# The experts' second bias moved from the combination into the last product of each unit

**Profiler page.** How to read it: one execution, slowest core, us unless ns; L and a number is a source line. 1 busy time by engine, 2 the same in 40 slices (tenths; PEclk the granted TensorE clock), 3 DMA queues, 4 the chain that set the end, 5 groups by cost and what they waited for, 6 DMA issues and landing times. The chain is left out here.

```text
span 2828.0 us, 26866 instructions
## 1 busy us (share of the span) xinstructions
PE 1957.3 (69%) x7430; PEld 1312.3 (46%) x7430; DVE 1368.5 (48%) x2596; ACT 891.4 (32%) x1939; POOL 1525.9 (54%) x1568
## 2 busy tenths in 40 slices
PE   5487877876756756757447488888888879785235
PEld 4354444444434434435336255655555556454223
DVE  6354434455655655656568322324424245245468
ACT  3423434443333432442415122231222213123124
POOL 2466666556556556656630566666666657660410
PEclk8788989887888977888775698998989989898555
DMA  5622323234334333433528512121212212215544
GB/s 177 231 85 81 92 84 90 80 108 141 104 100 131 120 98 113 134 102 94 173 62 279 185 35 48 35 67 35 67 34 48 55 47 54 50 35 177 154 127 162
DMA packets 197801, 289.22 MB, mean 102 GB/s; under 512 B 43782, under 2 KB 148323, under 8 KB 196386
## 3 DMA queue, kind: packets, MB, share of 16 engines
q0 software_dynamic: 63792, 121.66, 16.6%
q1 hardware_dynamic: 95458, 121.11, 12.9%
q10 hardware_dynamic: 38416, 44.96, 4.8%
HBM read 201.81 MB, written 85.80 MB: 102 GB/s over the span
## 5 line engine op out<-in xcount | busy, mean ns | idle before, releaser
L804 POOL DMA_INDIRECT ag_msg<-xn_tab,step_src x832 | 820.2, 986 | 522.6 <-PE ag_ps L1058 262.9
L1740 POOL DMA_INDIRECT edge_rows<-hx_d,gat_src x656 | 633.3, 965 | 351.4 <-issue 191.5
L1058 PE MATMUL ag_ps<-ag_msg,ag_hot 128*128 128x257 f32 x1664 | 504.1, 443 | 149.1 <-issue 70.3
L825 DVE TENSOR_TENSOR acc<-acc,ag_ps 128x257 f32 x832 | 351.7, 423 | 493.2 <-remote 171.3
L1928 PE MATMUL ex_psY<-co_rows 128*128 128x256 f32 x1568 | 408.5, 422 | 146.4 <-ACT co_rows L1982 68.7
L1058 PEld LDWEIGHTS ag_ps<-ag_msg,ag_hot 128*128 128x128 f32 x1664 | 332.1, 216 | 317.2 <-issue 141.1
L1928 PEld LDWEIGHTS ex_psY<-co_rows 128*128 128x128 f32 x1568 | 329.0, 213 | 223.7 <-ACT co_rows L1982 77.1
L1854 DVE TENSOR_TENSOR hi_one_low<-hi_numbers,hi_low 128x2048 bf16<-128x2048 f32 x64 | 146.4, 2288 | 522.9 <-remote 411.7
L1916 PE MATMUL ex_psF<-co_rows 128*128 128x448 f32 x896 | 359.4, 558 | 52.3 <-DMA ex_b<-in_b_dram 25.1
L1231 ACT ACTIVATE gat_self<-iota_row,step_nloc 128x128 f32<-128x128 f32 x832 | 263.2, 389 | 379.7 <-issue 229.1
L1916 PEld LDWEIGHTS ex_psF<-co_rows 128*128 128x128 f32 x896 | 172.9, 196 | 221.8 <-issue 166.7
(11 more groups left out here) (372 smaller groups left out, 2030.8 us busy)
## 6 DMA issues: line engine op xcount, KB each, us to landing
y_d<-co_rows ACTq DMA_DIRECT2D x28, 896.0 KB
co_rows<-y_d SPq DMA_DIRECT2D x28, 896.0 KB, 9.4
ag_msg<-xn_tab,step_src POOLq DMA_INDIRECT x832
xnT<-base_d SPq DMA_DIRECT2D x7, 1792.0 KB
edge_rows<-hx_d,gat_src POOLq DMA_INDIRECT x656
base_d<-xnT ACTq DMA_DIRECT2D x7, 1024.0 KB
sums_d<-edge_rows SPq DMA_DIRECT2D x5, 1344.0 KB
xg<-in_x_dram SPq DMA_DIRECT2D x7, 896.0 KB, 5.7
```

The costliest lines, as they stand in the source:

```text
L804: pool.indirect_dma_start(msg[:, q, u, 0:D], None, c.xn_tab, bass.IndirectOffsetOnAxis(ap=t.idx[:, at:at + 1], axis=0)).then_inc(s_g[q], 16)
L825: V.tensor_tensor(own, own, bank[u % BANKS][:, 0:ROWW], ALU.add).then_inc(s_acc, 1)
L1058: nc.tensor.matmul(bank[u % BANKS][:, 0:ROWW], hot[:, k, u, :], msg[:, k, u, :], start=True, stop=True).then_inc(s_mm, 1)
L1740: pool.indirect_dma_start(G[:, j % RING, w, :], None, c.hx_d, bass.IndirectOffsetOnAxis(ap=plan.idx[:, at + w:at + w + 1], axis=0)).then_i ...
```

**Timings so far.**

| what | value |
| --- | --- |
| median of 3 runs | 2799.16 us (2789.19 to 2806.39) |
| profiled execution, its own time | 2830.06 us |
| span of the profiled execution | 2828.0 us |
| mean granted clock of TensorE in it | 0.819 |
| TensorE busy, whole span | 1957.3 us (69%) |
| VectorE busy | 1368.5 us (48%) |
| ScalarE busy | 891.4 us (32%) |
| GpSimd busy | 1525.9 us (54%) |
| TensorE busy from 1650 to 2560 us | 747.3 of 910 us |
| VectorE busy from 2760 to 2828 us | 60.8 of 68 us |

**Computes.**

```python
# x: 6250 nodes x 256; 4 experts, hidden width 512, each node takes its two best-scored experts
scores = layernorm(gat(x) + b_gat, gamma, beta).reshape(M, HEADS, 4).mean(1)
topk_s, topk_i = top_k(scores, 2)
w = softmax(topk_s)
for ei in range(4):
    g = where(topk_i == ei, w, 0.0).sum(-1)
    hh = gelu(x @ W1[ei] + b1[ei])
    out = out + g[..., None] * (hh @ W2[ei] + b2[ei])
return x + out
```

**Modification.** The bias b2 is loaded once to three partitions at the start of the experts and split by VectorE into three bf16 parts, one to a partition. Each unit of the second layer gets a fifth product, of a matrix of ones (3 x 128, bf16) and the three parts (3 x 256, bf16), in the same accumulation. The combination loses the load of b2, the turning of the gates (TensorE, then a copy by ScalarE), the product with b2 and the addition from PSUM.

```diff
--- before.py
+++ after.py
@@ -1641,6 +1641,14 @@
             "in", "one", "hist", "sums", "hot", "hotp", "hotT"))
         sums_v = c.sums_d.rearrange("(p w) r -> p w r", p=P)
 
+        B = EXPERTS * D
+        b2, b2_rest = (one_low[0:3].rearrange("p a b c -> p (a b c)").bitcast(F32)[:, i * B:(i + 1) * B] for i in range(2))
+        b2_parts = one_high[0:3].rearrange("p a b c -> p (a b c)").bitcast(F32)[:, 0:B]
+        b2_near = one_high[0:3].rearrange("p a b c -> p (a b c)")[:, 2 * B:3 * B]
+        b2_of = sb("ex_b2_of", [3, 3])
+        b2_thirds = sb("ex_b2_thirds", [3, EXPERTS, D], BF16)
+        all_one = sb("ex_all_one", [3, P], BF16)
+        s_b2, s_b2_in = c.sem("ex_b2"), c.sem("ex_b2_in")
         lent = [x[:].rearrange("p e t d -> p (e t d)") for x in early]
         at = EXPERTS * KC * HID
         w1 = lent[0][:, 0:at].rearrange("p (e k n) -> p e k n", e=EXPERTS, k=KC)
@@ -1663,6 +1671,7 @@
             @block.sync
             def _(sp):
                 wide = sp.value_load(plan.width[0:1, 0:1], min_val=0, max_val=1)
+                sp.dma_start(b2, a["b2"].rearrange("(o e) d -> o (e d)", o=1).to_broadcast([3, EXPERTS * D])).then_inc(s_b2_in, 16)
                 sp.dma_start(hdst, a["gat_dst"]).then_inc(s_hin, 16)
                 sp.dma_start(hsrc, a["gat_src"]).then_inc(s_hin, 16)
                 sp.dma_start(yT, c.x2nT_d[:, :, 0:GN]).then_inc(s_yT, 16)
@@ -1806,6 +1815,24 @@
                     v.drain()
                     V.tensor_copy(plan.sums[:], G[:, j % RING, n - 1, 0:NV]).then_inc(s_done, 1)
 
+                V.memset(all_one[:], 1.0)
+                for k in range(3):
+                    V.tensor_scalar(b2_of[:, k:k + 1], c.iota_colf[0:3], float(k), None, ALU.is_equal)
+                v.wait_ge(s_b2_in, 16)
+                for k in range(3):
+                    v.drain()
+                    V.tensor_copy(b2_near, b2)
+                    v.drain()
+                    V.tensor_copy(b2_rest, b2_near)
+                    v.drain()
+                    V.tensor_tensor(b2, b2, b2_rest, ALU.subtract)
+                    if k == 0:
+                        V.tensor_scalar(b2_parts, b2_rest, b2_of[:, 0:1], None, ALU.mult)
+                    else:
+                        V.scalar_tensor_tensor(b2_parts, b2_rest, b2_of[:, k:k + 1], b2_parts, ALU.mult, ALU.add)
+                v.drain()
+                V.tensor_copy(b2_thirds[:].rearrange("p e d -> p (e d)"), b2_parts).then_inc(s_b2, 1)
+
                 V.tensor_tensor(keep[:], plan.dst[:, 1:W + 1], plan.dst[:, 0:W], ALU.is_equal)
                 V.memset(plan.top[:], -BIG)
                 V.memset(plan.sums[:], 0.0)
@@ -1925,9 +1952,11 @@
 
                         pe.wait_ge(s_yc, n + YB if u == 0 else n + 1)
                         for k in range(HC):
-                            last = nc.tensor.matmul(bank[:, 0:D], hh[:, k].rearrange("p a b -> p (a b)")[:, u * P:(u + 1) * P],
-                                                    w2[:, e, k, :], start=(k == 0), stop=(k == HC - 1))
-                        last.then_inc(s_s, 1)
+                            nc.tensor.matmul(bank[:, 0:D], hh[:, k].rearrange("p a b -> p (a b)")[:, u * P:(u + 1) * P],
+                                             w2[:, e, k, :], start=(k == 0), stop=False)
+                        if (g, e, u) == (0, 0, 0):
+                            pe.wait_ge(s_b2, 1)
+                        nc.tensor.matmul(bank[:, 0:D], all_one[:], b2_thirds[:, e, :], start=False, stop=True).then_inc(s_s, 1)
 
                 def hist(k):
                     pe.wait_ge(s_one, k + 1)
@@ -2052,11 +2081,8 @@
         widths = (HEADS, NV)
 
         buf = early + [sb(f"co_rows{i}", [P, EXPERTS + 1, GT, D]) for i in range(len(early), NB)]
-        gT = hot[0:EXPERTS, 0:GT, :].rearrange("p t l -> p (t l)")
-        b2 = sb("co_b2", [EXPERTS, D])
-        ps_gT = ps("co_ps_gT", [P, 1024])
-        ps_b = ps("co_ps_b", [P, 2048])
-        s_gTp, s_gT, s_bias, s_term, s_sum = (c.sem("co_" + n) for n in ("gTp", "gT", "bias", "term", "sum"))
+        ps_b = ps("co_ps_b", [P, 512])
+        s_term, s_sum = (c.sem("co_" + n) for n in ("term", "sum"))
         s_out = [c.sem(f"co_out{i}") for i in range(NB)]
         out_v = out.rearrange("(t p) d -> p t d", p=P)
 
@@ -2072,7 +2098,6 @@
         with nc.Block() as block:
             @block.sync
             def _(sp):
-                sp.dma_start(b2[:], a["b2"]).then_inc(s_in, 16)
                 for i, name in enumerate(("b_gat", "gamma", "beta")):
                     sp.dma_start(par[:, i, :], a[name].to_broadcast([P, HE])).then_inc(s_in, 16)
                 for g in range(len(early), GROUPS):
@@ -2105,30 +2130,11 @@
                     if t in (FIRST - 1, TILES - 1):
                         last.then_inc(s_sel, 1)
 
-                pe.wait_ge(s_in, 64)
-                for g in range(GROUPS):
-
-                    pe.wait_ge(s_exp_in, 4 if g < CUT else 7)
-                    if g:
-                        pe.wait_ge(s_gT, g)
-                    for u in range(GT):
-                        last = nc.tensor.transpose(ps_gT[0:EXPERTS, u * P:(u + 1) * P], gates[:, g * GT + u, :], c.ident[:])
-                    last.then_inc(s_gTp, 1)
-                    pe.wait_ge(s_gT, g + 1)
-                    if g:
-                        pe.wait_ge(s_sum, g)
-                    for u in range(GT):
-                        last = nc.tensor.matmul(ps_b[:, u * D:(u + 1) * D], gT[:, u * P:(u + 1) * P], b2[:], start=True, stop=True)
-                    last.then_inc(s_bias, 1)
-
             @block.scalar
             def _(act):
                 act.wait_ge(s_exp_in, 1)
                 nc.scalar.activation(scale[:], scale[:], ACT.Exp).then_inc(s_exp, 1)
 
-                def turned_gates(g):
-                    act.wait_ge(s_gTp, g + 1)
-                    nc.scalar.copy(gT, ps_gT[0:EXPERTS, 0:GN]).then_inc(s_gT, 1)
                 def terms(g):
 
                     b = buf[g % NB]
@@ -2153,7 +2159,6 @@
                     nc.scalar.activation(score[:, T], score[:, T], ACT.Exp).then_inc(s_exp, 1)
                     groups = range(CUT) if i == 0 else range(CUT, GROUPS)
                     for g in groups:
-                        turned_gates(g)
                         terms(g)
                         if g > groups[0]:
                             store(g - 1)
@@ -2225,7 +2230,7 @@
                 V.memset(rank[:, :, 0], 0.0)
                 for e in range(1, EXPERTS):
                     V.memset(rank[:, :, e], float(e))
-                v.wait_ge(s_in, 64)
+                v.wait_ge(s_in, 48)
                 V.tensor_scalar(par[:, 1:3, :], par[:, 1:3, :], 1.0 / HEADS, None, ALU.mult)
                 v.drain()
                 V.tensor_reduce(beta[:], par[:, 2, :].rearrange("p (h e) -> p e h", h=HEADS), AX_X, ALU.add)
@@ -2337,10 +2342,10 @@
                         v.drain()
                     for e in range(BY_ACT):
                         v.wait_ge(s_term, BY_ACT * g + e + 1)
-                        V.tensor_tensor(rows[EXPERTS], rows[EXPERTS], rows[e], ALU.add)
-                        v.drain()
-                    v.wait_ge(s_bias, g + 1)
-                    V.tensor_tensor(rows[EXPERTS], rows[EXPERTS], ps_b[:, 0:GT * D], ALU.add).then_inc(s_sum, 1)
+                        if e:
+                            v.drain()
+                        last = V.tensor_tensor(rows[EXPERTS], rows[EXPERTS], rows[e], ALU.add)
+                    last.then_inc(s_sum, 1)
 
                 gates_of(0)
                 for g in range(CUT):
```

**Estimate beforehand.** TensorE was taken to set the pace in the experts, VectorE in the combination. 2799 us plus 27 us of added products minus 19 us saved gave 2807 us, range 2789 to 2830 us, with chance 0.79 of within 1%.

**Effect.** About level: a run takes 0.41% more time than it did.

The changed kernel takes 2820.19 us (median of 35 runs, 2799.08 to 2841.11) against 2808.99 us for the kernel before on the same chips (35 runs): a ratio of 1.0041, interval 1.0023 to 1.0059, some 11 us slower (6 to 17 us). The profiled execution spans 2818.8 us. The profiled execution before was a slow one (2830 us where the median is 2809), but its experts and its combination took what they take in fast executions of kernels that leave the stage as it was or nearly so: 990.6 against 991.9 us and 117.3 against 118.0 us.

What follows compares the result with a forecast made beforehand.

Steps and rivals of the forecast that it cites:

- 27 us added in the experts: Experts' second layer: one bf16 product of 256 columns in each of 196 units, 0.137 us each, at most 43 us.
- The saving: Combination: seven groups lose VectorE's bias addition, 15 us; ScalarE no longer waits for turned gates, 4 us; together 19 us.
- The price of one added product: Experts' second layer: 0.137 us by columns from a 98-column bf16 pass of 0.053 us; upper bound 0.22 us.
- No slack in which the new product could hide, so it reaches the end in full.: Experts' phase: TensorE almost never free, seven units in 12.35 us without gap, so all added TensorE time lengthens the kernel.
- The splitting of the bias on VectorE: Before the first one-hot block: about 13 operations of some 1 us, mostly before TensorE needs that block; 0 to 3 us.
- The strongest way to the other side: Experts: bf16 pass hides under neighbouring weight loads, 0.053 us each, 10 us in all; combination still gives 19 us: 2790 us.

**Why the prediction was right, and what was wrong in it.**

The forecast was 2807 us, "within 1%", as a balance of 27 us added in the experts and 19 us saved in the combination, +8 us on a time before of 2799 us. Measured were 2820 us against 2809 us, +11 us or 0.4%, and the range held it. The main cause of the outcome: the experts take 25.4 us more and the combination 18.6 us less by the profile. With the experts' part of the change alone the kernel was 35 us slower (24 to 46), with the combination's part alone 29 us faster (17 to 40). The saving was foreseen rightly. That 27 us stood close to the 25 us is luck: two errors in it cancelled, a price per product three times too low and the assumption that all of it reaches the end.

- The saving. VectorE's addition of the bias in seven groups at 2.1 us, and ScalarE's wait for the turned gates in the first group at 4 us, made 19 us. Right in mechanism and size: the stretch from the first use of the gates went from 117.3 to 98.7 us, a group from 12.0 to 9.9 us.
- The price of one added product. Taken as 0.137 us, by columns from a bf16 pass of 98, with a whole f32 pass of 0.22 us as upper bound. Wrong, and outside the bound: it is 0.41 us, a unit (four f32 products and now the fifth) taking 2.135 us in place of 1.73 us. The product alone takes 0.21 us, to the start of the next pass. On top, it starts 0.10 us late, with its weights loaded only as it starts and not under the f32 pass before it, and the second f32 pass behind it is 0.10 us late too; these two gaps cost as much as the product. The kernel before showed the gap behind already: after its bf16 one-hot products, of 128 rows, the second f32 pass was 0.07 us late. It showed no gap in front of them, so that one does not come with the format alone; whether the three rows or the shared accumulation cause it was not tried. The Trainium skill (TensorE: Matmul & The Clock Gate, LDWEIGHTS) says that a load takes its time by columns and not by rows; the trace agrees: 0.09 us for 3 rows, 0.10 us for the 128 rows of the one-hot products.
- "No slack in which the new product could hide, so it reaches the end in full." Wrong, and it cancelled the first error. It was read from the last expert alone, which has no gathers beside it, though the table of the kernel before had TensorE busy for only 747 of 910 us. Over all experts TensorE was idle for 181 of 990.6 us and ran at a granted clock of 0.90. Of 80 us, 25 us came through; 37 us went into shorter stalls, and the busy time grew by 62 us only, at a granted clock of 0.92. Shown by taking the gathers away: with plain copies in their place TensorE's idle time in the stage was 15 us, its clock was granted in full, and the same change then cost 78 us of busy time, 76.6 us in the stage and 63 us in all, where the range had allowed 31. So the slack comes with the indirect gathers. It does not come from the store of the expert before: doubling that staging buffer changed the time by 0.1% (-0.2 to +0.4%).
- The splitting of the bias on VectorE, given 0 to 3 us. Right: from the block's start to the first product it took 21.7 us against 21.3 us before. The splitting held VectorE for some 14 us, so that it began the first one-hot block 7.3 us after the first product in place of 6.6 us before it; TensorE used that block at 14.0 us, as before (14.3 us).
- The strongest way to the other side, that the short pass hides and costs 10 us, did not come: nothing of it hides where TensorE runs without stalls.

How the gathers delay TensorE's completions, the signals by which the other engines learn that a product is done, stays open. The traces show that ScalarE, VectorE and GpSimd see them together, in 12 of the 20 stalls of over 3 us before (7 of the 16 after) some 2.2 to 3 us after the last gather had ended (GpSimd by then waited too), and that the stalls vanish without gathers. Whether the descriptors, the many small packets or GpSimd's own work do it was not separated, nor was why TensorE's idle time shrinks by 37 us when it has more to do. The Trainium skill (Perfetto Trace Analysis, Tensor Engine Instruction) says that the end shown for a product is computed and that the semaphore goes out only once PSUM has acknowledged the write. The trace agrees that the two can part: in one stall of the kernel before, TensorE's products end at 1969.6 us, and ScalarE, which had waited for 9.68 us, is released at 1974.97 us.

**What to carry to other kernels.**

Price an added operation by one of the same kind in the same surroundings, with the gaps before and behind it, and not by its columns: a short bf16 product among f32 ones cost 0.41 us, where it alone took 0.21 and its columns promised 0.137. Before calling an engine the pace-setter, subtract its busy time from the whole stage, and not from the cleanest stretch: 181 us of idle time in 990 said that part of any added work could vanish. When two errors may cancel, run each half of the change alone, and then take away what gives the slack.

**What the runs showed of the hardware that was not expected.**

Indirect gathers of 128 rows, issued by GpSimd at one per 1.25 us, made a stage longer in which TensorE seemed to be the limit: the same experts took 990.6 us with 641 gathers beside them and 746.8 us with plain copies. Of these 244 us, 166 are TensorE's idle time (181 against 15 us) and 78 its busy time (809.5 against 731.6 us for the same products): its granted clock was 0.90 with the gathers and 1.00 without. The clock was seen to fall in a stretch with stalls: from 2030 to 2040 us of the kernel before TensorE was busy for 3.6 of 10 us, its granted clock went to 0.89 and 0.50, and it was 0.59 over the next 5 us, in which TensorE was busy throughout.

A bf16 product of 3 rows and 256 columns between f32 products cost 0.41 us, half of it in gaps in front and behind; bf16 products of 128 rows had no gap in front, and 0.07 us behind.
